# Second coupling call of a macaron block: the first layer's two outputs from three products in place of four

## The chip, the cores and the metric

The kernel runs on all 8 cores of one Trainium2 chip; each core computes one of the 8 batch items by itself, and no core waits for another. The metric is the device time in microseconds of the slowest core, and the time of a kernel is the median of its runs.

## What is computed

The input of a core is 2048 tokens of 1024 features, held as features by tokens. Two layers follow one another. Layer 0 is a half-weighted coupling network, a causal attention, and the same coupling network again; layer 1 is a half-weighted ternary feed-forward, a causal attention, and the same feed-forward. The change touches only the second coupling network of layer 0:

```python
def _twist(x):
    o_r, o_i, p_r, p_i = jnp.split(x, 4, axis=-1)
    return jnp.concatenate([p_r, -p_i, -o_r, o_i], axis=-1)
out = x                                   # x: layernorm of the residual
for _ in range(3):                        # three cycles
    tf = coupling_net(out)                # 1024 -> 1024 -> 512 -> 256 -> 1, gelu, then sigmoid
    coupling = 0.1 + adaptive_range * (0.7 * gf + 0.3 * tf - 0.5) * 2.0
    out = out + coupling * _twist(out)
```

Since the twist applied twice gives minus the identity, `out` is always a x + b twist(x), with one a and one b per token. The kernel therefore computes the first layer's two products Y1 = W1 x and Y2 = W1 twist(x) once per tile, and each of the three cycles mixes them.

## The kernel before

Tokens go in 4 tiles of 512. `u` holds the normed input of each tile in bf16 (8 chunks of 128 features), `x` the f32 residual. A cycle is numbered y = 3t + k (tile t, cycle k).

First layer. `pe_l1` (L452 to L474) makes one of 16 outputs of a tile, n = 16t + g, by 8 matmuls of 128x512: for g below 8 it is chunk g of Y1, from `u`; for g from 8 it is chunk g - 8 of Y2, from `u` and from `nub`, which holds the four chunks of the twist that carry a minus. They go round in PSUM banks 0 to 2, and VectorE copies each to bf16 in `Y0b` or `Y1b` (`dve_ev`, L712). `nub` is made by two VectorE instructions (`dve_nu`, L698 and L699). The TensorE order is written out by hand in `pe_ffn0`. Tile 0's first layer runs ahead of the cycles, with the layernorm of tile 3 between its first outputs. Tile t + 1's first layer is handed out as fillers (`pe_fill`) in the cycles of tile t: one filler of 8 matmuls behind the second layer, one behind the third, three behind the fourth (four where k = 2), so 5, 5 and 6 in the cycles of a tile. In the cycles of tile 3 the fillers are 16 blocks of the next feed-forward (`pe_fc`, L1234) instead.

A cycle. ScalarE takes the gelu of the first layer (L654; for k = 0 straight from Y, otherwise from `mix`). TensorE does the second layer (L589, 32 matmuls), filler, third layer (L600, 8), filler, fourth layer (L608, 2 matmuls), fillers. ScalarE takes the gelus L660 (4) and L667 (2) and the tanh L677. VectorE then makes the coefficients and mixes pairs of chunks (L791, L792 for k = 0; L802 to L804 for k = 1). For k = 2 it updates the residual instead: coefficients L806 to L810, products L822 and L824 over all 8 chunks, sums L827 to L831, and the f32 addition L836. In VectorE's program order `dve_nu` of tile t + 2 and the evacuation of that tile's first filler come behind the whole update of tile t.

```python
            for k in range(3):
                y = 3 * t + k
                if k == 0 and t < 3:
                    self.dve_nu(call, t + 1)
```

Around it. The layernorm of a tile is a cast L374, a mean by matmuls L325, two copies on ScalarE L358 and L359, squares L351 and L365, the mean of squares by matmuls L334, and VectorE L379, L381, L386. ScalarE sums `u` over tokens (`act_gsum`, L550), from which VectorE's L556 starts a small global network (L504 to L529) that must end before the first cycle. In y = 7 the layernorm of the next feed-forward's tile 0 is threaded in: its mean behind the first filler after the fourth layer, its mean of squares behind the third. SyncE fetches `wfcA` once the last filler's matmuls are done and `wfcB` after tile 2's update. GpSimd computes nothing in this stretch, it only issues DMAs: the weights `cn1b` once the attention's query products are done, `cn2` once the scores are done (L845), then the small weights after the attention's last value product (L415 to L418).

Of the kernel before, what the change touches and what calls it, by code (L numbers as in the profile page):

```python
# [169 lines left out]
class Kern:  # L170
# [22 lines left out]
    def alloc(self):  # L193
# [243 lines left out]
    def sp_ffn0(self, call):  # L437
        s, Q, sb = self.s, self.Q, self.sb
        if call == "a":
            for n in range(32):  # L440
                if n >= 3:
                    Q.wait_ge(*s["qsa"].ge(n - 3))
                Q.dma_start(sb["qaA"][:, n % 3], self.wsrc("wprT")[:, n]).then_inc(*s[f"qa{n % 3}"].dma(n))
            Q.wait_ge(*s["l1"].ge("a", 79))
            Q.dma_start(sb["x"][:, 3], self.tile("xT", 3)).then_inc(*s["xre"].dma())
        else:
            Q.wait_ge(*s["l1"].ge("b", 63))
            Q.dma_start(sb["wfcA"], self.wsrc("wfcq")[:, :, 0:2048]).then_inc(*s["fw"].dma("a"))
            Q.wait_ge(*s["xup"].ge("b", 2))
            Q.dma_start(sb["wfcB"], self.wsrc("wfcq")[:, :, 2048:4096]).then_inc(*s["fwB"].dma("a"))  # L450
# [24 lines left out]

    def pe_wvo(self, g):
# [65 lines left out]
    def act_gsum(self, call, t, junk):  # L542
# [4 lines left out]
        for c in range(8):  # L547
# [11 lines left out]
    def pe_ffn0(self, call):  # L559
# [16 lines left out]
        if call == "b":  # L576
            T.wait_ge(*s["pvt"].ge(3, 7))
# [45 lines left out]
    def act_ffn0(self, call):  # L623
# [10 lines left out]
        else:  # L634
            S.wait_ge(*s["radd"].ge(3, 7))
            self.ln_act1(("b", 3), sb["x"][:, 3], 7, ("b", 2))
            self.ln_act2(("b", 3))
        self.act_gsum(call, 3, sb["junk"])
        self.act_gc(call)
        for t in range(4):  # L640
            for k in range(3):
# [35 lines left out]
                S.activation(sb["tT"], self.bank(5), AF.Tanh, bias=sb["scal"][:, 1:2], scale=0.5).then_inc(*s["tz"].up(call, y))  # L677
                if call == "b" and y == 6:
# [13 lines left out]
    def dve_nu(self, call, t):  # L692
# [8 lines left out]
    def dve_ev(self, call, t, g):
        s, V, sb = self.s, self.V, self.sb
        n = 16 * t + g
        if n >= 64 and call == "b":
# [7 lines left out]
        V.tensor_copy(dst, self.bank(n % 3)).then_inc(*s["y"].up(call, n))  # L712

# [5 lines left out]
    def dve_ffn0(self, call):  # L719
# [25 lines left out]
        else:  # L745
# [463 lines left out]
    def pe_fc(self, call, t, m):  # L1209
# [662 lines left out]
```

## Time and profile before

| what | us |
|---|---|
| runs of the kernel | 2617.08, 2622.59, 2725.58 |
| median | 2622.59 |
| the profiled execution, own time | 2624.36 |
| its span on the slowest core (core 6) | 2623.2 |
| TensorE busy in the span | 2337.4 (89%) |
| VectorE busy | 1524.7 (58%) |
| ScalarE busy | 1287.0 (49%) |
| GpSimd busy | 38.2 (1%) |
| mean granted TensorE clock, core 6 | 0.968 |

The busy times are shares over stages with different limits. A matmul's own duration (379 ns for 512 columns) overlaps with its neighbours, so the pace of TensorE is read from the distance between starts. The second coupling call lies from about 735 to 1041 us of the span.

### The profile page before, as it was taken

What the parts mean: (1) busy time and instruction counts of PE and PEld (TensorE: products, weight loads), DVE (VectorE), ACT (ScalarE), POOL (GpSimd) and SP (SyncE); (2) the same over time, 40 slices, a digit from 0 to 9 for tenths busy, and PEclk for the clock granted to TensorE, in tenths of its full rate; (3) what the DMA queues carried; (4) which work ended last, traced back from release to release, by engine and by line L of the source; (5) the groups of instructions that cost most, each with busy time, mean ns of one, the idle gap of its engine ahead of it and who ended that gap; (6) DMA issues with size and microseconds to landing.
All of it is one profiled execution on the core that took longest, in us unless ns stands there. A gap on an engine that the chain in (4) does not pass through costs nothing.

```text
span 2623.2 us, 34477 instructions; the slowest of 8 cores (2597.7 to 2623.2 us)
## 1 busy us (share of the span) xinstructions
PE 2337.4 (89%) x11510; PEld 974.0 (37%) x11510; DVE 1524.7 (58%) x2377; ACT 1287.0 (49%) x1947; POOL 38.2 (1%) x64
## 2 busy tenths in 40 slices
PE   0688989988969998999999988797989989999998
PEld 0233434443424433444444322232222234444443
DVE  0567766686645778474847555445432247567583
ACT  0656635432455566252625124556778855344360
POOL 0001000000000000000000000000000000000000
PEclk9899999999989999999999989799999999999999
DMA  9156653566210011000201330111020030000000
GB/s 213 51 146 196 156 89 104 173 188 193 65 25 1 1 58 46 31 33 1 65 33 33 82 83 1 37 65 37 1 89 9 1 129 1 33 1 33 1 33 32
DMA packets 84184, 168.41 MB, mean 64 GB/s; under 512 B 7600, under 2 KB 30256, under 8 KB 84016
## 3 DMA queue, kind: packets, MB, share of 16 engines
q1 hardware_dynamic: 59024, 122.73, 14.3%
q0 software_dynamic: 22256, 43.19, 8.5%
q8 instruction: 100, 1.64, 0.3%
q10 hardware_dynamic: 2736, 0.29, 0.1%
q14 instruction: 68, 0.56, 0.1%
HBM read 165.34 MB, written 27.26 MB: 73 GB/s over the span
## 4 chain that ended last, share of the span: by engine, by line
PE 74%; DVE 8%; ACT 7%; issue 5%; DMA 5%; ACTq 1%; DVEq 0%; SPq 0%; POOLq 0%
PE ps L1260 17%; PE ps L1234 16%; PE ps L473 5%; PE ps L589 5%; PE ps L1491 4%; PE ps L1646 3%; PE ps L1662 3%; PE ps L1526 2%; PE ps L1488 2%; PE ps L949 2%; PE ps L1668 2%; ACT p L1719 2%; PE ps L325 2%; PE ps L993 1%; DMA wprq<-qo 1%
## 5 line engine op out<-in xcount | busy, mean ns | idle before, releaser
L1260 PE MATMUL ps<-h,wpr 128*128 128x512 bf16 x2048 | 449.8, 381 | 0.0
L1719 ACT ACTIVATE p<-ps,neg 128x1024 bf16<-128x1024 f32 (+1 forms) x320 | 299.2, 982 | 84.0 <-PE ps L1646 83.3
L1260 PEld LDWEIGHTS ps<-h,wpr 128*128 128x128 fp8e4 x2048 | 200.8, 98 | 246.5 <-issue 8.4
L1234 PE MATMUL ps<-u,wfcB 128*128 128x512 bf16 x1024 | 224.9, 382 | 5.2 <-ACT h L1283 5.2
L1234 PE MATMUL ps<-u,wfcA 128*128 128x512 bf16 x1024 | 223.6, 379 | 1.4 <-DMA wfcA<-wfcq 1.4
L1283 ACT ACTIVATE h<-ps 128x512 bf16<-128x512 f32 x256 | 152.3, 595 | 113.3 <-PE ps L1234 99.0
L1368 DVE SCALAR_TENSOR_TENSOR ft<-fmean,negc,ps 128x512 f32<-128x512 f32 x64 | 47.8, 747 | 250.8 <-PE ps L1260 226.6
L589 PE MATMUL ps<-h,cn 128*128 128x512 bf16 x768 | 178.9, 389 | 12.8 <-ACT h L654 12.0
L1327 DVE TENSOR_TENSOR acc<-acc,h 128x512 f32<-128x512 f32 x248 | 171.0, 690 | 28.0 <-ACT h L1283 8.5
L1332 DVE TENSOR_TENSOR acc<-acc,hsq 128x512 f32<-128x512 f32 x248 | 171.1, 690 | 1.0 <-issue 1.0
L1286 ACT ACTIVATE hsq<-h 128x512 bf16<-128x512 bf16 x256 | 161.3, 630 | 13.6 <-DVE acc L1332 5.9
L1646 PE MATMUL ps<-u,kT 64*128 64x512 bf16 (+3 forms) x640 | 116.2, 357 | 36.5 <-ACT p L1719 33.7
L1234 PEld LDWEIGHTS ps<-u,wfcB 128*128 128x128 fp8e4 x1024 | 100.5, 98 | 128.5 <-issue 9.4
L1234 PEld LDWEIGHTS ps<-u,wfcA 128*128 128x128 fp8e4 x1024 | 100.0, 98 | 122.4 <-issue 1.8
L1662 PE MATMUL ps<-p,v 128*64 128x512 bf16 (+3 forms) x640 | 121.6, 376 | 5.8 <-DVE p L1755 2.8
L589 PEld LDWEIGHTS ps<-h,cn 128*128 128x128 bf16 x768 | 74.3, 99 | 114.5 <-issue 34.6
L325 PE MATMUL ps<-u,onesd 128*128 128x512 bf16 x192 | 51.0, 414 | 72.8 <-DVE u L374 69.9
L1668 PE MATMUL ps<-p,ones 128*64 128x512 bf16 (+3 forms) x640 | 114.4, 354 | 1.0 <-DVE osum L1735 1.0
L473 PE MATMUL ps<-u,cn1a 128*128 128x512 bf16 x384 | 98.1, 390 | 18.4 <-DVE Y0a L712 8.7
L654 ACT ACTIVATE h<-mix,cn_b 128x512 bf16<-128x512 bf16 x128 | 84.9, 713 | 43.3 <-DVE mix L804 31.7
L473 PE MATMUL ps<-u,cn1b 128*128 128x512 bf16 x384 | 95.4, 386 | 1.5 <-DVE Y1b L712 1.5
L878 DVE SCALAR_TENSOR_TENSOR qo<-qs,qt,ql 128x1024 fp8e4<-128x1024 f32 x64 | 82.2, 1284 | 24.5 <-DMA wprq<-qo 14.6
(264 smaller groups left out, 3176.6 us busy)
## 6 DMA issues: line engine op xcount, KB each, us to landing
qaA<-wprT SPq DMA_DIRECT2D x32, 512.0 KB, 7.4
qaD<-wfcT POOLq DMA_DIRECT2D x32, 512.0 KB, 8.3
qs<-wfcT SPq DMA_DIRECT2D x32, 512.0 KB, 4.9
qs<-wprT SPq DMA_DIRECT2D x32, 512.0 KB, 4.9
x<-xs_a SPq DMA_DIRECT2D x7, 2048.0 KB, 9.8
x<-xT SPq DMA_DIRECT2D x5, 2048.0 KB, 38.7
wpr<-wprq SPq DMA_DIRECT2D x2, 4096.0 KB, 15.3
xs_a<-x SPq DMA_DIRECT2D x4, 2048.0 KB, 7.1
```

Source lines behind the costliest of these rows:

```text
L473: i = T.matmul(b, w[:, c, g % 8 * 128:g % 8 * 128 + 128], src, start=(c == 0), stop=(c == 7))
L589: i = T.matmul(self.bank(3 + m), sb["cn2"][:, c, m * 128:m * 128 + 128], sb["h1"][:, c, :], start=(c == 0), stop=(c == 7))
L1234: i = T.matmul(self.bank(self.fbank(call, t, m)), self.wfc(m)[:, c, :], sb["u"][:, t % 2, c, :], start=(c == 0), stop=(c == 7))
L1260: i = T.matmul(self.bank(self.fbank(call, t, 32 + m)), sb["wpr"][:, c, m * 128:m * 128 + 128], self.hx(c), start=(c == 0), stop=(c == 31))
L1283: S.activation(self.hx(m), self.bank(self.fbank(call, t, m)), AF.Gelu).then_inc(*s["h"].up(call, t, m))
L1286: own(S.activation(sb["hsq"][:, m % 2], self.hx(m), AF.Square), s["h"]).then_inc(*s["hq"].up(call, t, m))
L1327: own(V.tensor_tensor(sb["acc1"], sb["acc1"], hm, ALU.add), s["a1"]).then_inc(*s["a1"].up(call, t, m))
L1332: own(V.tensor_tensor(sb["acc2"], sb["acc2"], sb["hsq"][:, m % 2], ALU.add), s["a2"]).then_inc(*s["a2"].up(call, t, m))
L1646: m = T.matmul(self.bank(i % 2 * 2 + h, c0), sb["kT"][hp, p, kb * 128:kb * 128 + 128], self.qo(t)[hp, p, c0:], start=True, stop=True)
L1662: T.matmul(self.bank(4, c0)[hp, :], sb["v"][:, kb, p * 128 + 64 * h:p * 128 + 64 * h + 64], sb["p1"][:, i % 4, h, c0:], start=first, stop= ...
L1668: m = T.matmul(self.bank(5, c0)[hp, :], sb["ones1"][:, 0:64], sb["p1"][:, i % 4, h, c0:], start=first, stop=last)
L1719: S.activation(sb["p1"][:, i % 4, :, c0:], src[:, :, c0:], AF.Exp, bias=sb["neg1"][:, t, p:p + 1], scale=0.125).then_inc(*s["p1"].up(i))
```

## The change

The first layer's weights are cut by the half of the input that they multiply: W_lo (chunks 0 to 3) and W_hi (chunks 4 to 7). With the signed chunks of the twist, K = W_lo (u_lo + twisted u_hi), P1 = (W_hi -/+ W_lo) u_hi and P2 = (W_lo +/- W_hi) u_lo (the upper sign for the first two chunks, the lower for the others) give Y1 = K + P1 and Y2 = K - P2. A unit m of a tile is 12 matmuls (4 each for K, P1, P2) and makes chunk m of both outputs. GpSimd forms the two weight sums once; VectorE forms the input sum per tile in `nub`; ScalarE copies K from PSUM to an f32 buffer of two places, behind the gelus L660 (the unit of place 0), behind the gelus L667 (place 1) and behind the tanh L677 (place 2, for k = 0 and 1); VectorE evacuates by an addition and a subtraction. Units take the filler places 0, 1, 2 of k = 0 and k = 1 and the places 0 and 1 of k = 2; the others stay empty.

```diff
+    def pool_weights(self):
+        G.wait_ge(*s["cn1"].ge("b"))
+        for h in range(2):
+            c = slice(512 * h, 512 * h + 512)
+            G.tensor_tensor(w3[:, 0:2, c], w[:, 0:2, c], w[:, 4:6, c], ALU.add).then_inc(*f.up(h, 0))
+            G.tensor_tensor(w3[:, 2:4, c], w[:, 2:4, c], w[:, 6:8, c], ALU.subtract).then_inc(*f.up(h, 1))
+            own(G.tensor_tensor(w[:, 4:6, c], w[:, 4:6, c], w[:, 0:2, c], ALU.subtract), f).then_inc(*f.up(h, 2))
+            G.tensor_tensor(w[:, 6:8, c], w[:, 6:8, c], w[:, 2:4, c], ALU.add).then_inc(*f.up(h))
...
     def pool_ffn0(self, call):
...
+            G.wait_ge(*s["qout"].ge(63))
+            self.pool_weights()
             G.wait_ge(*s["pv"].ge(3, 7))
...
     def sp_ffn0(self, call):
...
-            Q.wait_ge(*s["l1"].ge("b", 63))
+            Q.wait_ge(*s["y"].ge("b", 63))
             Q.dma_start(sb["wfcA"], self.wsrc("wfcq")[:, :, 0:2048]).then_inc(*s["fw"].dma("a"))
...
+    def pe_l1b(self, t, m):
+        n, o = 16 * t + m, 3 * (m % 2) if t == 0 else 0
+        col = slice(m * 128, m * 128 + 128)
+        if t == 0 and m == 0:
+            T.wait_ge(*s["gw"].ge(m // 4))
+            T.wait_ge(*s["exp"].ge(39))
+        if t == 0 and m == 1:
+            T.wait_ge(*s["pvt"].ge(3, 7))
+        if t == 0 and m == 4:
+            T.wait_ge(*s["gw"].ge(1))
+        if m == 0:
+            T.wait_ge(*s["lnu"].ge(("b", t)))
+            T.wait_ge(*s["nu"].ge("b", t))
+        if t == 0 and m >= 2:
+            T.wait_ge(*s["y"].ge("b", n + 6))
+        elif t:
+            T.wait_ge(*s["y"].ge("b", n + 7 if m else n - 1))
+        for c in range(4):
+            i = T.matmul(self.bank(o), w[:, c, col], nu[:, c, :], start=(c == 0), stop=(c == 3))
+        i.then_inc(*s["l1k"].up(t, m))
+        for c in range(4):
+            i = T.matmul(self.bank(o + 1), w[:, 4 + c, col], u[:, 4 + c, :], start=(c == 0), stop=(c == 3))
+        i.then_inc(*s["l1"].up("b", n))
+        for c in range(4):
+            i = T.matmul(self.bank(o + 2), w3[:, c, col], u[:, c, :], start=(c == 0), stop=(c == 3))
+        i.then_inc(*s["l1"].up("b", n + 8))
...
+    def unit(self, g):
+        k, j = min(g // 5, 2), g - 5 * min(g // 5, 2)
+        return 3 * k + j if j < 3 and 3 * k + j < 8 else None
...
+    def act_k1(self, t, m):
+        S.wait_ge(*s["l1k"].ge(t, m))
+        if t or m >= 2:
+            S.wait_ge(*s["y"].ge("b", 16 * t + m + 6 if m >= 2 else 16 * t - 2 + m))
+        S.activation(sb["k1"][:, m % 2, :], self.bank(3 * (m % 2) if t == 0 else 0), AF.Identity).then_inc(*s["k1"].up(t, m))
...
     def act_ffn0(self, call):
...
-            self.ln_act1(("b", 3), sb["x"][:, 3], 7, ("b", 2))
+            self.ln_act0(("b", 3), sb["x"][:, 3], ("b", 2))
+            self.act_k1(0, 0)
+            self.ln_act1c(("b", 3), 7, ("b", 2))
+            self.act_k1(0, 1)
+            self.ln_act1b(("b", 3), sb["x"][:, 3])
+            self.act_k1(0, 2)
             self.ln_act2(("b", 3))
-        self.act_gsum(call, 3, sb["junk"])
+            for m in range(3, 7):
+                self.act_k1(0, m)
+                self.act_gsum(call, 3, sb["junk"], (2 * m - 6, 2 * m - 5))
+            self.act_k1(0, 7)
...
+                b3 = call == "b" and t < 3
+                if b3:
+                    self.act_k1(t + 1, 3 * k)
...
+                if b3:
+                    self.act_k1(t + 1, 3 * k + 1)
...
+                if b3 and k < 2:
+                    self.act_k1(t + 1, 3 * k + 2)
...
     def dve_nu(self, call, t):
...
+        if call == "b":
+            V.tensor_tensor(nu[:, 0:2, :], u[:, 0:2, :], u[:, 4:6, :], ALU.add).then_inc(*s["nu"].up(call, t, 0))
+            V.tensor_tensor(nu[:, 2:4, :], u[:, 2:4, :], u[:, 6:8, :], ALU.subtract).then_inc(*s["nu"].up(call, t))
+            return
...
+    def dve_evb(self, t, m):
+        k1 = sb["k1"][:, m % 2, :]
+        V.wait_ge(*s["k1"].ge(t, m))
+        V.wait_ge(*s["l1"].ge("b", n))
+        V.tensor_tensor(Y[:, m, :], k1, self.bank(o + 1), ALU.add).then_inc(*s["y"].up("b", n))
+        V.wait_ge(*s["l1"].ge("b", n + 8))
+        V.tensor_tensor(Y[:, m + 8, :], k1, self.bank(o + 2), ALU.subtract).then_inc(*s["y"].up("b", n + 8))
```

In `pe_ffn0` the loop over the 16 outputs of tile 0 becomes a loop over 8 units, with the mean of the layernorm of tile 3 behind unit 0 and its mean of squares behind unit 1; `dve_ffn0` and `pe_fc` follow (L379 and L381 of that layernorm behind unit 1's evacuation, L386 behind unit 2's; the feed-forward's first block waits for the last evacuation). Tile 0's units use two sets of three PSUM banks in turn; the units of tiles 1 to 3 all use banks 0 to 2, and each waits until the unit before it is evacuated whole.

## Rows read from the trace of the kernel before

**Rows 1.** Busy time by window, tile 1's cycles (us, busy and count by engine, clock, DMA):

```profile
841.00:897.00 56.00, 55.42 (x255) 24.54 (x254) 39.40 (x55) 28.62 (x46) 0.00 (x0) 1.00 0.00 1
```

**Rows 2.** Timeline of TensorE through tile 0's cycles (start, duration, instruction, count):

```profile
798.15 1.89 PE L473 MATMUL ps<-u,cn1b 128*128 128x512 bf16 x8
...
803.76 5.34 PE L473 MATMUL ps<-u,cn1b 128*128 128x512 bf16 x24
...
808.94 7.07 PE L589 MATMUL ps<-h,cn 128*128 128x512 bf16 x32
...
815.85 1.89 PE L473 MATMUL ps<-u,cn1b 128*128 128x512 bf16 x8
...
821.46 2.32 PE L473 MATMUL ps<-u,cn1b 128*128 128x512 bf16 x10
...
827.25 7.68 PE L589 MATMUL ps<-h,cn 128*128 128x512 bf16 x32 [0.45 <-ACT h L654]
...
834.76 0.60 PE L473 MATMUL ps<-u,cn1b 128*128 128x512 bf16 x2
...
840.38 0.59 PE L473 MATMUL ps<-u,cn1b 128*128 128x512 bf16 x2
...
847.28 2.97 PE L589 MATMUL ps<-h,cn 128*128 128x512 bf16 x13
```

**Rows 3.** Timeline of ScalarE, the first gelus after three ends of the fourth layer:

```profile
806.90 2.66 ACT L654 ACTIVATE h<-mix,cn_b 128x512 bf16<-128x512 bf16 x4 [2.14 <-DVE mix L792]
...
826.39 1.33 ACT L654 ACTIVATE h<-mix,cn_b 128x512 bf16<-128x512 bf16 x2 [3.93 <-DVE mix L804]
...
841.28 4.99 ACT L654 ACTIVATE h<-Y1b,cn_b 128x512 bf16<-128x512 bf16 x8
```

**Rows 4.** Timeline of VectorE, the end of tile 0's update and what follows it:

```profile
853.45 4.42 DVE L836 TENSOR_TENSOR x<-x,Y0b 128x4096 f32<-128x4096 f32 x1
...
857.79 0.42 DVE L698 TENSOR_SCALAR nub<-u 128x1024 bf16<-128x1024 bf16 x1
```

**Rows 5.** Timeline, instructions of the shapes that the change adds:

```profile
690.36 0.69 DVE L1155 TENSOR_TENSOR pt<-ps,rv 128x512 bf16<-128x512 f32 x1 [0.51 <-PE ps L993]
...
754.43 0.58 ACT L359 ACTIVATE var<-ps 128x512 f32<-128x512 f32 x1
...
850.26 0.68 DVE L827 TENSOR_TENSOR Y0b<-Y0b 128x1024 bf16<-128x1024 bf16 x1
```

**Rows 6.** Windows (clock third from the right) and timeline behind idle stretches of TensorE:

```profile
746.00:750.00 4.00, 3.64 (x10) 1.36 (x11) 1.41 (x3) 3.72 (x12) 0.00 (x0) 0.57 0.54 70
...
746.36 3.39 PE L325 MATMUL ps<-u,onesd 128*128 128x512 bf16 x8 [7.77 <-DVE u L374]
...
197.22 7.07 PE L589 MATMUL ps<-h,cn 128*128 128x512 bf16 x32 [2.43 <-ACT h L654]
```

**Rows 7.** The chain of waits, tile 0's first layer behind the layernorm:

```profile
759.11 22.77 PE ps L473 x96
```

**Rows 8.** Timeline of VectorE at both ends of tile 0's first layer:

```profile
743.26 0.42 DVE L698 TENSOR_SCALAR nub<-u 128x1024 bf16<-128x1024 bf16 x1
...
782.58 0.20 DVE L556 TENSOR_REDUCE gx<-gacc 128x8 f32<-128x32 f32 x1
```

**Rows 9.** Timeline of TensorE in y = 7:

```profile
938.15 0.60 PE L473 MATMUL ps<-u,cn1b 128*128 128x512 bf16 x2
...
941.60 1.03 PE L334 MATMUL ps<-sq,onesd 128*128 128x512 bf16 x4
```

**Rows 10.** Timeline of ScalarE in y = 9:

```profile
977.78 0.60 ACT L1283 ACTIVATE h<-ps 128x512 bf16<-128x512 f32 x1 [2.42 <-DVE x L836]
```

**Rows 11.** GpSimd and VectorE at the end of the scores, and a group of GpSimd's issues:

```profile
682.59 2.97 POOL L845 DMA_DIRECT2D cn<-cn_w  x1 [57.64 <-PE ps L969]
682.79 7.06 DVE L374 CAST u<-x 128x4096 bf16<-128x4096 f32 x3
...
L415 POOL DMA_DIRECT2D gc<-gc_w x2 | 1.8, 888 | 50.5 <-PE ps L993 50.5
```

More of the change, by code:

```diff
@@ L254, in alloc @@
         at("nub", [128, 4, 512], BF16, so)
+        at("cn1s", [128, 4, 1024], BF16, so + 4 * K)
+        at("k1", [128, 2, 512], F32, so + 12 * K)
         at("cn2", [128, 8, 512], BF16, so + 64 * K)
@@ L474, in pe_l1 @@
         i.then_inc(*s["l1"].up(call, n))
+    def pe_l1b(self, t, m):
+        s, T, sb = self.s, self.T, self.sb
+        u, w, nu, w3 = sb["u"][:, t], sb["cn1b"], sb["nub"], sb["cn1s"]
+        n, o = 16 * t + m, 3 * (m % 2) if t == 0 else 0
[23 more added lines that the diff above has]
+        i.then_inc(*s["l1"].up("b", n + 8))
     def pe_wvo(self, g):
@@ L486, in pe_wvo @@
         i.then_inc(*s["l1"].up("a", n))
+    def unit(self, g):
+        k, j = min(g // 5, 2), g - 5 * min(g // 5, 2)
+        return 3 * k + j if j < 3 and 3 * k + j < 8 else None
     def pe_fill(self, call, t, g):
+        if call == "b" and t < 3:
+            if self.unit(g) is not None:
+                self.pe_l1b(t + 1, self.unit(g))
+            return
         if t < 3:
@@ L540, in dve_coef, with act_gsum @@
         V.wait_ge(f.sem, f.n)
-    def act_gsum(self, call, t, junk):
+    def act_k1(self, t, m):
+        s, S, sb = self.s, self.S, self.sb
+        S.wait_ge(*s["l1k"].ge(t, m))
+        if t or m >= 2:
+            S.wait_ge(*s["y"].ge("b", 16 * t + m + 6 if m >= 2 else 16 * t - 2 + m))
+        S.activation(sb["k1"][:, m % 2, :], self.bank(3 * (m % 2) if t == 0 else 0), AF.Identity).then_inc(*s["k1"].up(t, m))
+    def act_gsum(self, call, t, junk, chunks=range(8)):
         s, S, sb = self.s, self.S, self.sb
@@ L546, in act_gsum @@
         g = s["gacc"]
-        for c in range(8):
+        for c in chunks:
             if c % nj == 0 and g.n:
@@ L564, in pe_ffn0 @@
             self.ln_e2(("a", 0), 7)
-        for g in range(16):
+        for m in range(8 if call == "b" else 0):
+            self.pe_l1b(0, m)
+            if m == 0:
+                T.wait_ge(*s["lnvar"].ge(("b", 2)))
+                self.ln_mean(("b", 3), sb["u"][:, 3], 7)
+            if m == 1:
+                self.ln_e2(("b", 3), 7)
+        for g in range(16 if call == "a" else 0):
             self.pe_l1(call, 0, g)
-            t = g // 4 + 1 if call == "a" else 3
-            if (call == "a" and g < 12) or (call == "b" and g < 4):
+            t = g // 4 + 1
+            if g < 12:
                 if g % 4 == 1:
@@ L707, in dve_ev @@
             return self.dve_fc("a", 0, g)
+        if call == "b":
+            m = self.unit(g)
+            return self.dve_evb(t, m) if m is not None else None
         if g == 0 and t >= 2:
@@ L712, in dve_ev @@
         V.tensor_copy(dst, self.bank(n % 3)).then_inc(*s["y"].up(call, n))
+    def dve_evb(self, t, m):
+        s, V, sb = self.s, self.V, self.sb
+        n, o = 16 * t + m, 3 * (m % 2) if t == 0 else 0
+        Y = sb[f"Y{t % 2}b"]
+        if m == 0 and t >= 2:
+            V.wait_ge(*s["xup"].ge("b", t - 2))
+        k1 = sb["k1"][:, m % 2, :]
[4 more added lines that the diff above has]
+        V.tensor_tensor(Y[:, m + 8, :], k1, self.bank(o + 2), ALU.subtract).then_inc(*s["y"].up("b", n + 8))
     def dve_q(self, n):
@@ L749, in dve_ffn0 @@
             self.ln_cast(("b", 3), x[:, 3], u[:, 3])
-            for g in range(16):
-                self.dve_ev("b", 0, g)
-                if g == 3:
+            for m in range(8):
+                self.dve_evb(0, m)
+                if m == 1:
                     self.ln_dve1(("b", 3), u[:, 3], 7)
-                if g == 5:
+                if m == 2:
                     self.ln_dve2(("b", 3), u[:, 3])
```

9 lines of the change are left out of this document (7 added, 2 removed), and 2 rows, old and new, of the table SIGS.

## The prediction

> **What bounds the kernel now.** I read four views in this order. First the busy time by window: through tile 1's cycles, 56.0 us from second layer to second layer, TensorE is busy 55.42 us at full clock [rows 1]. So its work sets the pace there: 3 cycles of 42 matmuls and 16 outputs of 8, 254 matmuls. The 24 fillers in the second row of [rows 2] take 808.94 - 803.76 = 5.18 us, 0.216 us each, and 254 x 0.216 = 54.9 us.
>
> Second the TensorE timeline [rows 2], since the saving of matmuls counts only where TensorE has no other wait close behind. I call E the end of a cycle's second layer (first filler's start) and Z the end of its fourth layer. E to Z is 803.76 - 798.15 = 5.61 us in y = 0, the same in y = 1 (821.46 - 815.85) and y = 2. Z to the next second layer is 5.18 us in y = 0, 5.79 in y = 1 (with 0.45 idle) and 6.90 in y = 2.
>
> Third ScalarE: how soon could the next second layer start with nothing in between? TensorE started 0.86 us behind the first gelu where it stood waiting (827.25 [rows 2], its gelu at 826.39 [rows 3], that is Z + 4.93). In y = 0 the first gelu comes at 806.90, so 807.76 = Z + 4.0; in y = 2, where the gelu needs no mix, at 841.28, so 842.14 = Z + 1.76 [rows 3]. The fillers hide just this.
>
> Fourth VectorE at a tile's end [rows 4]: from Z = 840.38 the residual addition starts at Z + 13.1, and `nub` of tile 2 is begun at 857.79, Z + 17.4. Before, that was harmless: `nub` is wanted by the ninth output only.
>
> **The change part by part.** Matmuls: 4 tiles x 16 x 8 = 512 become 4 x 8 x 12 = 384. 128 x 0.216 = 27.6 us less work on TensorE, 6.9 per tile. A unit takes 12 x 0.216 = 2.6 us.
>
> Copies of K: 32 on ScalarE. The nearest row is 0.58 us (0.5 apart when in a row) for a PSUM read to f32 [rows 5]; between 0.5 and 0.7. Evacuation: still 16 VectorE instructions a tile, now with an f32 and a PSUM operand; nearest row 0.69 us, 0.61 apart [rows 5], and the old copy cost the same. So nothing is gained or lost in that count. `nub` becomes two additions of 0.68 [rows 5] in place of two of 0.42, +0.5 us.
>
> E to Z in a cycle with two units. Unit a runs to E + 2.6; ScalarE's four gelus end at E + 2.0, K's copy at E + 2.6, the two evacuations at E + 3.95. Third layer to E + 4.33, so unit b starts without a wait, to E + 6.92, and Z = E + 7.35. That is +1.74 against 5.61: the two 12-matmul units are longer than two 8-matmul fillers, and they stand ahead of the fourth layer. Unit b is evacuated at E + 7.7 (K's copy waits behind two gelus), so unit c waits 0.4 and ends at Z + 3.0.
>
> Z to the next second layer: y = 0 is now set by the mix, Z + 4.0 in place of 5.18: -1.18, so with the above +0.6 for the cycle. k = 1 was already set by it, Z + 5.79 stays: +1.7 in y = 1 and y = 4. k = 2 has no filler left, Z + 1.76 in place of 6.90: -5.14, with +1.74 it is -3.4, in y = 2 and y = 5. So in the middle cycles the saved matmuls turn into idle time (2.8 us in k = 1), and only the tile's boundary gains.
>
> Then the new wait. In y = 3 and y = 6 the first unit begins with K, and K reads `nub`. TensorE is there at Z + 1.76 + 6.91 = Z + 8.7. VectorE must first end the update of the last tile: 17.4 us [rows 4] less the four evacuations between (4 x 0.6) = Z + 15.0 to 15.2, then two additions, 1.3: Z + 16.5. TensorE waits 7.9 us; behind it wait the third layer, gelus, tanh and mix, since all are in one order. Behind an idle stretch of that length (7.77 us) the trace shows a granted clock of 0.57 of full speed, which is mostly the lower level, 1.2 GHz, and 8 matmuls in 3.39 us, 0.43 each [rows 6]. From those 8 to the unit's whole 12 at 0.43 in place of 0.216 cost 1.7 to 2.6, I take 2.1. With the +0.6 of k = 0: 7.9 + 2.1 + 0.6 = +10.6, twice.
>
> y = 7: E to Z +1.7, but the mean and the mean of squares of the next layernorm no longer have two fillers between them (941.60 - 938.15 = 3.45 us [rows 9], of which the two ScalarE copies between need some 1.4): -2.05. Sum -0.3. y = 8: +1.7 up to Z. From there to tile 3's first tanh the chain goes over VectorE: ScalarE's gelu L1283 waits for tile 2's residual addition [rows 10], and that comes four evacuations sooner: -2.4. `wfcA` is asked for one evacuation later but arrives at about Z + 8.5, before its reader. From y = 9 on nothing differs.
>
> Tile 0's first layer. Unit 0 needs `nub`, which starts at 743.26 [rows 8] and now ends at 744.6; two outputs that ran before 739 fall in ScalarE's time of sums until 752 and cost nothing there. What ends last is the layernorm of tile 3, whose ScalarE part has one copy of K more ahead: +0.5. From there 96 matmuls in 22.77 us [rows 7] become 72: -5.2. Bank waits don't bind: with two sets of banks each unit is evacuated 1.3 us before its set is wanted. The reduction at 782.58 [rows 8] comes 4.7 sooner.
>
> GpSimd's sums: behind the scores' end and the DMA issue L845, so from 685.6 [rows 11]; four must be done by 744.6, 14.6 us each. No row shows a GpSimd addition. From below 0.69 us, VectorE's price for one; from above, a DMA issue of 2.97 us, the longest GpSimd row. All eight would end between 691 and 709: hidden. But L845 took 2.97 us beside VectorE's casts where its like (L415) took 0.88, so the two engines hinder each other. VectorE's cast, its L379 and its additions L1157 stand in the attention's last tile, ahead of TensorE's means. Between 0 (only GpSimd gives way) and 3 such instructions x 2.97 = 9 us; I take 2, nearer to the bottom, since 0.69 is the row of the same operation. The Trainium skill (SBUF — State Buffer, "Who interferes with whom") says that a VectorE instruction with two SBUF inputs and a GpSimd instruction that reads SBUF exclude one another for a whole instruction. By its GPSIMD Engine Reference (3.1, 2.6 cycles an element at 1.2 GHz) one sum would take an estimated 2.2 us and each of the chain's three would lose up to that, 6.6 us in place of 2; by the trace no size can be given.
>
> A last term: in k = 1 TensorE now idles 2.8 us, and behind 2.43 us of idle time 32 matmuls still went at full pace, 7.07 us [rows 6]; 0 to 4, I take 0.4 for both.
>
> Sum: -4.7 + 0.6 + 2 x 1.7 - 2 x 3.4 + 2 x 10.6 - 0.3 + 1.7 - 2.4 + 0.4 + 2.0 = +15.1 us. The profiled execution took 2624.4 us (span 2623.2), so 2639.5; the median of the runs is 1.8 lower, so 2637.7 us, 0.6% slower.
>
> **The rivals.**
> 1. The gaps are filled after all and the work alone counts: 2622.6 - 27.6 = 2595. For it speaks the 55.42 of 56.0 us [rows 1]; against it that the fillers hid a chain (the first gelu at Z + 3.1 and Z + 4.9 [rows 3]) that stays. 3%.
> 2. VectorE's update is not what the first unit waits for (faster than before): `nub` ready when TensorE comes. That takes 20 us off the sum: 2617.7. It decides as soon as wait and cold clock together fall under 2.5 us a tile instead of 10. Against it is VectorE's program order, with some 14 us of coefficients, products and the addition [rows 4] that the change leaves as they are. 8%.
> 3. VectorE loses to GpSimd's sums at each meeting on the chain: 2637.7 + 7 = 2645. For it, L845's stretch; against it, the short time of eight instructions. 15%.
> 4. The 2.8 us gaps of y = 1 and y = 4 also halve the clock, and the second layer behind them, paced by the mix at 1.9 us for 8 matmuls, would go at 3.4 for two of four steps: 2 x 3 more, 2643. 11%.
> 5. GpSimd's sums are not ready at 744.6, at 25 us each it would be 785.6: +41, 2679. No row is near it. 2%.
>
> **How the numbers follow.** My forecast has 61%, with its own range 2630 to 2645. The range goes down to 2617, to take in rival 2, and up to 2654: both ends of GpSimd's term (-2, +7), cold clock (3 to 5 us more), and the price of a copy. Under 2617 lies rival 1, above it rival 5. What a measurement of this kernel can tell from no change is about 2%, 52 us. The whole work taken away is 27.6 us, so faster by that much has 1%, slower by that much (rival 5) 3%, and within it 96%.
>
> **What would show it.** Right, if TensorE has an idle time of 7 to 8 us ahead of K in y = 3 and y = 6, released by VectorE's `nub`, with the granted clock near a half behind it; if E to Z is 7.3 us, Z to the second layer 4.0, 5.8 and 1.8; if the reduction L556 comes some 3 to 5 us sooner; and if a tile takes about 65 us in place of 56. Wrong, if `nub` is there before TensorE, if units wait for ScalarE's copies by more than 0.4 us, if table loads appear around the copies, or if VectorE's instructions between 685 and 717 start several us later than before.

## The result, and the profile after

The changed kernel takes 2643.5 us (median of 4 runs), the kernel before took 2620.5 us (median of 4): ratio 1.0092 [1.0072, 1.0112], so it is slower by 19 to 29 us, under 1.2% and well clear of no change. In some executions of either kernel the cores of one die run slower (one of the four here took 2962.7 us); all ratios and intervals below leave these out, the medians do not. The forecast was +15.1 us, in a range of -6 to +31. The profiled execution has a span of 2642.4 us on its slowest core, core 5.

The clearest way through the two traces is a list of marks: the last tile's scores end (first row `ps<-P,ones` of TensorE), `nub` of tile 0 begins, the global reduction starts, then S, E and Z of each cycle (starts of the second layer, end of the second layer, end of the fourth), up to the first `wfcB` block. From the scores' end to that block it is 344.8 us before and 369.9 after, +25.1, and from the Z of y = 9 on 46.2 and 46.1. So the difference lies between. Where the stretch begins differs from core to core and from execution to execution, whatever the kernel (681.88 us on the core shown before, 675.90 on the one after), and so spans of single executions compare worse than the stretch does. Over all eight cores of the two profiled executions the stretch takes 342.8 to 348.3 us before (middle value 343.6) and 367.9 to 370.1 after (368.4). By piece, on the slowest cores:

| from one mark to the next | before | after | measured | forecast |
|---|---|---|---|---|
| scores' end to `nub` | 61.38 | 72.90 | +11.5 | +2.0 |
| `nub` to the global reduction | 39.32 | 32.26 | -7.1 | -4.7 |
| y = 0, S to S | 20.18 | 20.65 | +0.5 | +0.6 |
| y = 1 and y = 4, S to S, each | 18.31, 18.32 | 20.03, 20.04 | +1.7 | +1.7 (+0.2 of clock) |
| y = 2 and y = 5, S to S | 20.03, 20.03 | 16.61, 16.89 | -3.4, -3.1 | -3.4 |
| y = 3 and y = 6, S to S | 17.70, 17.70 | 28.61, 29.36 | +10.9, +11.7 | +10.6 |
| y = 7 from E, to y = 8 | 17.12 | 17.42 | +0.3 | -0.3 |
| y = 8 to Z | 12.81 | 14.54 | +1.7 | +1.7 |
| Z of y = 8 to Z of y = 9 | 22.61 | 21.31 | -1.3 | -2.4 |

Most of the pieces came within 1 us of the forecast. The term that failed is the first. Over the eight cores it is 61.3 to 62.1 us before and 71.0 to 73.1 after, +9.7 by the middle values, and the second, `nub` to the reduction, is 37.8 to 39.3 before (38.0) and 32.3 after, -5.7.

Windows of core 5 of the changed kernel (busy us and instructions of each engine, granted clock, DMA share, GB/s):

```profile
675.90:748.80 72.90, 47.70 (x195) 19.37 (x192) 44.57 (x31) 28.16 (x51) 27.27 (x13) 0.83 0.19 27
827.94:835.45 7.51, 7.38 (x32) 2.90 (x33) 5.92 (x10) 4.86 (x8) 0.00 (x0) 1.00 0.00 0
859.75:864.34 4.59, 4.59 (x12) 1.63 (x13) 0.69 (x1) 0.60 (x1) 0.00 (x0) 0.55 0.00 0
984.20:990.30 6.10, 6.10 (x15) 2.17 (x16) 6.00 (x6) 4.15 (x7) 0.00 (x0) 0.51 0.31 120
```

And of the kernel before, core 6, the first stretch and the start of the 96 matmuls of [rows 7]:

```profile
681.88:743.26 61.38, 46.04 (x211) 19.63 (x208) 33.53 (x30) 28.17 (x51) 6.07 (x5) 0.94 0.21 31
759.11:765.00 5.89, 5.89 (x19) 2.20 (x18) 1.68 (x3) 1.35 (x2) 0.00 (x0) 0.66 0.01 3
```

In the first stretch ScalarE is as busy as before, but VectorE is busy for 44.57 us in place of 33.53 with one instruction more. The 11 us are not an idle time, they stand inside VectorE's own instructions. Timeline of VectorE there, changed kernel:

```profile
676.80 15.30 DVE L376 CAST u<-x 128x4096 bf16<-128x4096 f32 x3
692.03 0.68 DVE L1261 TENSOR_TENSOR pt<-ps,rv 128x512 bf16<-128x512 f32 x1
692.74 1.90 DVE L1263 TENSOR_TENSOR x<-x,pt 128x512 f32<-128x512 f32 x1
...
699.09 2.36 DVE L1263 TENSOR_TENSOR x<-x,pt 128x512 f32<-128x512 f32 x1
701.37 2.28 DVE L381 TENSOR_TENSOR u<-u,mub 128x4096 bf16<-128x4096 bf16 x1
```

and of GpSimd:

```profile
677.49 2.14 POOL L416 TENSOR_TENSOR cn1s<-cn1b 128x1024 bf16<-128x1024 bf16 x1
679.58 2.12 POOL L417 TENSOR_TENSOR cn1s<-cn1b 128x1024 bf16<-128x1024 bf16 x1
681.77 4.05 POOL L418 TENSOR_TENSOR cn1b<-cn1b 128x1024 bf16<-128x1024 bf16 x1
685.79 4.17 POOL L419 TENSOR_TENSOR cn1b<-cn1b 128x1024 bf16<-128x1024 bf16 x1
689.92 4.17 POOL L416 TENSOR_TENSOR cn1s<-cn1b 128x1024 bf16<-128x1024 bf16 x1
694.05 2.58 POOL L417 TENSOR_TENSOR cn1s<-cn1b 128x1024 bf16<-128x1024 bf16 x1
```

The three casts of 7.06 us in [rows 11] take 15.30 (7.05, 4.21 and 4.20): their own 7.06 and the four sums that end in that time, of 2.12 each, make 15.5, as if one engine stood still while the other worked; the f32 additions of the attention (0.69 us where nothing disturbs them) take 1.90 and 2.36. Of GpSimd's sums the first two keep their 2.14 and 2.12 beside the longest of the casts, the next three take 4.05 to 4.17: both engines stretch. The one VectorE instruction that keeps its time, L1261 with 0.68, has an operand in PSUM and one in SBUF. The L381 at 701.37, behind the last sum (698.78, 2.12 us), has its 2.28 again.

TensorE of the changed kernel, the cycles y = 1 to y = 3, y = 6 and y = 9 (idle time before the group and its releaser in brackets):

```profile
827.94 7.67 PE L658 MATMUL ps<-h,cn 128*128 128x512 bf16 x32 [2.37 <-ACT h L733]
835.45 1.03 PE L513 MATMUL ps<-nub,cn1b 128*128 128x512 bf16 x4
...
842.36 0.59 PE L677 MATMUL ps<-h,w4r 128*128 128x512 bf16 x2
844.55 7.07 PE L658 MATMUL ps<-h,cn 128*128 128x512 bf16 x32 [1.59 <-ACT h L733]
859.75 1.87 PE L513 MATMUL ps<-nub,cn1b 128*128 128x512 bf16 x4 [8.13 <-DVE nub L786]
861.41 1.91 PE L516 MATMUL ps<-u,cn1b 128*128 128x512 bf16 x4
863.12 1.39 PE L519 MATMUL ps<-u,cn1s 128*128 128x512 bf16 x4
864.34 1.89 PE L669 MATMUL ps<-h,cn 128*128 128x512 bf16 x8
...
868.66 0.59 PE L677 MATMUL ps<-h,w4r 128*128 128x512 bf16 x2
869.76 1.02 PE L513 MATMUL ps<-nub,cn1b 128*128 128x512 bf16 x4 [0.51 <-DVE Y0b L818]
...
925.44 1.86 PE L513 MATMUL ps<-nub,cn1b 128*128 128x512 bf16 x4 [8.28 <-DVE nub L786]
...
984.20 8.04 PE L658 MATMUL ps<-h,cn 128*128 128x512 bf16 x23 [5.71 <-ACT h L733]
```

From E = 835.45 to Z = 842.36 + 0.43 it is 7.34 us (forecast 7.35); in [rows 2] it was 5.61. From there to the next second layer it is 844.55 - 842.79 = 1.76, as forecast. Then K of tile 2's first unit waits 8.13 us for `nub`, in y = 6 8.28 (forecast 7.9). By the window of 859.75 the granted clock is 0.55 of full speed behind it, mostly the lower level of 1.2 GHz, and the 12 matmuls of the unit take 4.59 us in place of 2.59: 2.0 us lost, forecast 2.1 (1.6 in y = 6, 925.44 to 929.62). In y = 6 the time from Z to the next second layer is 5.09 us, 1.0 more than in y = 3; why is not shown. Behind the shorter gap of 2.37 us the clock stayed at 1.00 (window of 827.94). Unit c waits 0.51 us, forecast 0.4.

### The profile page after: what moved, and what is told of

Its sections match the earlier page's. It is cut to its first block, busy times and chain, and to the rows that moved or that the text cites. A ratio compares the mean times of both kernels' runs of the same rounds, so it can differ in the third digit from the quotient of the medians.

```text
span 2642.4 us, 34329 instructions; the slowest of 8 cores (2625.0 to 2642.4 us)
## 1 busy us (share of the span) xinstructions
PE 2324.6 (88%) x11382; PEld 963.8 (36%) x11382; DVE 1539.5 (58%) x2377; ACT 1304.4 (49%) x1979; POOL 59.5 (2%) x72
## 4 chain that ended last, share of the span: by engine, by line
PE 72%; DVE 10%; ACT 7%; issue 6%; DMA 4%; ACTq 1%; DVEq 0%; SPq 0%; POOLq 0%
PE ps L1366 17%; PE ps L1340 16%; PE ps L658 5%; PE ps L1597 4%; PE ps L1752 3%; PE ps L1768 3%; PE ps L1632 2%; PE ps L1594 2%; PE ps L1055 2%; PE ps L1774 2%; ACT p L1825 2%; PE ps L327 2%; PE ps L489 2%; PE ps L1099 1%; PE ps L669 1%
## 5 line engine op out<-in xcount | busy, mean ns | idle before, releaser
L489 PE MATMUL ps<-u,cn1a 128*128 128x512 bf16 x384 | 98.0, 389 | 15.1 <-DVE Y1a L805 5.5
L336 PE MATMUL ps<-sq,onesd 128*128 128x512 bf16 x192 | 57.1, 402 | 42.4 <-ACT sq L367 27.8
L1752 PEld LDWEIGHTS ps<-u,kT 64*128 64x128 bf16 x640 | 33.6, 93 | 166.5 <-issue 166.3
## 6 DMA issues: line engine op xcount, KB each, us to landing
wpr<-wprq SPq DMA_DIRECT2D x2, 4096.0 KB, 15.5
```

The lines of the kernel that those rows point to most:

```text
L489: i = T.matmul(b, w[:, c, g % 8 * 128:g % 8 * 128 + 128], src, start=(c == 0), stop=(c == 7))
L1752: m = T.matmul(self.bank(i % 2 * 2 + h, c0), sb["kT"][hp, p, kb * 128:kb * 128 + 128], self.qo(t)[hp, p, c0:], start=True, stop=True)
```

## The experiments

The theory behind what follows: (1) the 11.5 us of the first stretch are GpSimd's sums and VectorE's instructions hindering each other; (2) y = 3 and y = 6 lose 11 us each by `nub`'s place in VectorE's order, and some of that by the clock; (3) behind `nub`, the residual update itself is the next wait. Rivals: that the removed outputs or their time slot make the first stretch longer, that the copies of K do, and that `nub` alone is what tile 2 and 3 wait for.

**b_sums: the kernel before, with GpSimd's sums alone.** They go to buffers that nothing reads.

```diff
+            G.wait_ge(*s["qout"].ge(63))
+            self.pool_weights()
             G.wait_ge(*s["pv"].ge(3, 7))
```

> The kernel before, with the eight GpSimd sums of the change alone, at the place where the change has them (behind the last threshold piece and the scores), written to buffers that nothing reads; nothing else of the change is in it. Theory: the sums and VectorE's two-input instructions and casts exclude one another, and that made 11.5 us of the change (from the scores' end to VectorE's nub instruction 72.9 us in place of 61.4). Then this kernel is 8 to 12 us slower than before, ratio 1.003 to 1.0045, its three casts L374 together take about 15 us in place of 7.1, and the additions to x at the first two value products 1.9 to 2.4 us in place of 0.69. Rival, that the 11.5 us came from elsewhere (the core's own pace, the new wait for nub): casts may stretch but the nub instruction comes at most 3 us later, ratio 0.999 to 1.001.

Ratio to before 1.0036 [1.0023, 1.0048]. From the scores' end to `nub` 71.04 us on the slowest core, +9.7 on the kernel before. Over the eight cores it is 71.0 to 73.1 us, the same range as in the changed kernel, so the whole loss of this piece comes with the sums, without any other part of the change. The whole stretch is 355.9 us on the slowest core, +11.1: y = 9 is 3.5 us longer there, since its filler waits 3.29 us for the weights `wfcA` (1.37 in the kernel before) and the matmuls behind that wait are slow. Over the eight cores the stretch is +10.3 by the middle values. VectorE of b_sums:

```profile
678.40 15.30 DVE L376 CAST u<-x 128x4096 bf16<-128x4096 f32 x3
693.63 0.68 DVE L1171 TENSOR_TENSOR pt<-ps,rv 128x512 bf16<-128x512 f32 x1
694.34 1.90 DVE L1173 TENSOR_TENSOR x<-x,pt 128x512 f32<-128x512 f32 x1
...
700.89 4.20 DVE L381 TENSOR_TENSOR u<-u,mub 128x4096 bf16<-128x4096 bf16 x1
```

The same 15.30 for the casts; here the last sum (700.50, 2.45 us) also meets the bf16 subtraction L381, 4.20 in place of 2.28.

**a_vsums: the changed kernel, the eight sums on VectorE,** ahead of the attention's last value product, where VectorE has time.

```diff
-            G.wait_ge(*s["qout"].ge(63))
-            self.pool_weights()
...
             for m in range(8):
+                if t == 3 and m == 7:
+                    self.dve_weights()
                 V.wait_ge(*s["pv"].ge(t, m))
```

> The changed kernel with the eight weight sums on VectorE in place of GpSimd, in the stretch in which VectorE stands idle (10.9 us ahead of the last value product of the first attention's last tile); 8 x 0.61 = 4.9 us there. Theory (GpSimd and VectorE exclude one another): with no sum on GpSimd the stretch from the scores' end to nub is 61.4 to 62 us again, so 11 us less than the changed kernel, ratio to before 1.004 to 1.006. Rival (GpSimd's part of the loss is only what holding the sums back gave, 9 us, the rest is the core's pace): 63.5 us or more.

Ratio 1.0053 [1.0040, 1.0065] in place of 1.0092. The first stretch is 61.65 us (61.3 to 62.1 over the eight cores, the range of the kernel before), and the whole 359.2, 10.6 less than after. The timeline has the casts back and one sum at 0.69, the price of [rows 5], a third of GpSimd's 2.12:

```profile
678.48 7.06 DVE L376 CAST u<-x 128x4096 bf16<-128x4096 f32 x3
...
719.58 0.69 DVE L416 TENSOR_TENSOR cn1s<-cn1b 128x1024 bf16<-128x1024 bf16 x1
```

With b_sums this settles theory (1) from both sides: the sums alone bring the loss, and with the sums on VectorE it is gone while all the rest of the change stays.

**a_late: the sums stay on GpSimd, later,** behind tile 1's `u`, where VectorE has less to do.

```diff
             G.wait_ge(*s["qout"].ge(63))
+            G.wait_ge(*s["lnu"].ge(("b", 1)))
             self.pool_weights()
```

> The changed kernel with the GpSimd sums held back until the layernorm of tile 1 of the second coupling call is done (one more wait on GpSimd's queue). VectorE then has one idle stretch of about 11 us, and the sums (2.1 us each alone, 17 in all) meet few of its instructions. Theory: 8 to 11 us come back, 2632 to 2636, ratio to before 1.0045 to 1.006. Rival, that the sums now delay VectorE's L381 and L388 of the next layernorm or the small weights' DMAs behind them on GpSimd's queue: nothing or less than 4 us back.

Ratio 1.0068 [1.0046, 1.0090]; the first stretch is 63.76 us, the whole 360.9, 9.0 less than after. The stretch came as expected; the ratio was to be 1.0045 to 1.006 and its middle value missed that, though the interval reaches down to 1.0046. GpSimd's sums now take 2.12 to 2.62; the last one still meets L381, with 4.20 us for it. It is the overlap that costs, not the sums.

**a_again: the changed kernel itself** in a second session, to have the measure's own spread.

> The changed kernel itself, as the base on this chip for the others: ratio to before 1.007 to 1.011. By stretches: scores' end to the nub instruction 72.9 us, nub to the reduction L618 32.3, a wait of 8.1 and 8.3 us ahead of K in y = 3 and y = 6.

Ratio 1.0098 [1.0083, 1.0114], whole stretch 369.85 us, as in the first profile.

**a_nu: the additions for `nub` early,** behind the coefficients of the tile's last cycle, ahead of the products.

```diff
-                if k == 0 and t < 3:
+                if k == 0 and t < (3 if call == "a" else 1):
                     self.dve_nu(call, t + 1)
...
+                    if call == "b" and t < 2:
+                        self.dve_nu("b", t + 2)
                     self.dve_ev(call, t + 1, 12)
```

> The changed kernel with the two nub additions of tiles 2 and 3 moved ahead of the long instructions of the tile's update, behind its coefficients. Theory: the wait of 8.1 and 8.3 us ahead of K in y = 3 and y = 6 goes, and the half clock behind it, 20 us; but the first unit can be evacuated only behind the whole update (about 17 us behind the fourth layer's end, now with the additions in it), and the second unit waits for that, so a wait of some 4 us stands in front of the second unit's K. Net 11 to 14 us back, ratio to before 1.003 to 1.005. Rival, that nub was only the last of several equal waits (evacuation, ScalarE's copy): less than 4 us back, ratio 1.0075 or more. A second rival, that the evacuation costs nothing: 20 us back, ratio 1.001 to 1.002.

Ratio 1.0074 [1.0056, 1.0092], whole stretch 363.9. The expectation missed: 11 to 14 us were to come back and 5.9 did. Unit 0 no longer waits, the next one does. TensorE and VectorE of a_nu:

```profile
852.01 1.03 PE L513 MATMUL ps<-nub,cn1b 128*128 128x512 bf16 x4
...
854.61 1.89 PE L669 MATMUL ps<-h,cn 128*128 128x512 bf16 x8
861.53 1.86 PE L513 MATMUL ps<-nub,cn1b 128*128 128x512 bf16 x4 [5.04 <-DVE Y0b L818]
```

```profile
855.44 4.42 DVE L944 TENSOR_TENSOR x<-x,Y0b 128x4096 f32<-128x4096 f32 x1
860.10 0.69 DVE L816 TENSOR_TENSOR Y0b<-k,ps 128x512 bf16<-128x512 f32 x1 [0.24 <-DVE x L944]
```

Unit 1 needs unit 0's banks free; its evacuation writes `Y0b`, which holds the products of the residual update, so it stands behind the f32 addition L944. And behind 5.04 us of idle time the lower clock is there again, 1.86 us for four matmuls. So `nub` was the first of two waits on the same update, and taking it away leaves the second with its own cold clock: theory (3).

**a_split: as a_nu and a_late, and the addition cut in two,** its first chunk ahead of unit 0's evacuation, the other seven behind.

```diff
+                    if call == "b" and t < 2:
+                        V.tensor_tensor(xt[:, 0:1], xt[:, 0:1], m1[:, 0:1], ALU.add).then_inc(*up.up(call, t, 6))
+                        self.dve_evb(t + 2, 0, True)
+                        V.tensor_tensor(xt[:, 1:8], xt[:, 1:8], m1[:, 1:8], ALU.add).then_inc(*s["xup"].up(call, t))
+                    else:
+                        V.tensor_tensor(xt, xt, m1, ALU.add).then_inc(*s["xup"].up(call, t))
```

> The changed kernel with both edits (sums late, nub early), and in addition the residual addition of tiles 0 and 1 cut in chunk 0 and chunks 1 to 7, with the evacuation of the next but one tile's unit 0 between them. Theory: 9 us from the sums, 12 from nub, 3 for each of two tiles from the earlier evacuation, against 24 us lost: 2614 to 2624, ratio 0.998 to 1.001, so about as fast as before. If the tile is bound by something else then (VectorE's total, the chain of gelus and mixes), it stays above 1.003.

Ratio 1.0020 [1.0005, 1.0035], whole stretch 347.6. The wait of unit 1 is 1.31 us, S to Z of y = 3 15.7 us in place of 24.5 (12.5 in the kernel before). What is left is behind Z: the seven chunks take 3.88 us and push the coefficients out, 6.5 us to the next second layer in place of 4.1.

**a_spread: sums on VectorE, early `nub`, and the addition in eight pieces,** each just ahead of the evacuation that needs its chunk.

```diff
+        if t >= 2:
+            up, xm = s["upw"], sb["x"][:, t - 2, m, :]
+            V.wait_ge(up.sem, up.n)
+            V.tensor_tensor(xm, xm, Y[:, m, :], ALU.add).then_inc(*(s["xup"].up("b", t - 2) if m == 7 else up.up("b", t - 2, 10 + m)))
```

> The changed kernel with the sums on VectorE, the nub additions ahead of the tile's long instructions, and the residual addition of tiles 0 and 1 cut into 8 pieces, each just ahead of the evacuation that needs its chunk of the buffer. Theory: over the version with the split addition (347.6 us from the scores' end to the first block of wfcB, before 344.8) it saves 2.5 us at the sums and about 2 us a tile, so 340 to 343 us in that stretch, ratio to before 0.997 to 1.000. Rival (the chain of gelus, mixes and copies with two units ahead of the fourth layer costs what the fewer matmuls give): 345 us or more, ratio 1.001 or more.

Ratio 0.9994 [0.9984, 1.0004], whole stretch 341.9 us. In a further session:

> The version with sums on VectorE, early nub and the cut residual addition once more, as the base on this chip: ratio to before 0.998 to 1.001, scores' end to the first wfcB block 341.9 us.

Ratio 0.9993 [0.9979, 1.0007], 342.5 us. So all the loss is gone, and the kernel is as fast as before the change, not faster to a degree that these runs resolve: 27.6 us less work on TensorE, and 2.3 to 2.9 us less in the stretch on the slowest cores (0.7 by the middle values of the eight cores, 342.9 beside 343.6).

**a_warm: the changed kernel, with 32 matmuls that nothing reads in each wait for `nub`,** so that TensorE is not idle.

```diff
+            if t >= 2:
+                T.wait_ge(*s["tg"].ge("b"))
+                for i in range(32):
+                    T.matmul(self.bank(7), w[:, i % 8, col], u[:, i % 8, :], start=True, stop=True)
             T.wait_ge(*s["nu"].ge("b", t))
```

> The changed kernel with 32 more matmuls on TensorE, whose results nothing reads, in the two waits for nub (y = 3 and y = 6; about 6.9 of the 8.1 us). It tells the wait from the half clock behind it. Theory: the wait stays (K starts where it did), and the unit behind it takes 2.6 us in place of 4.6, so about 2 us less for each of two tiles: fourth layer's end of y = 3 7.3 us behind K's start in place of 9.3; 3.5 to 4.5 us back in all, ratio lower by 0.0015. Rival (the slow unit is an effect of something other than the idle time): no change in the unit's time.

TensorE of a_warm:

```profile
860.40 7.07 PE L510 MATMUL ps<-u,cn1b 128*128 128x512 bf16 x32
868.70 1.02 PE L517 MATMUL ps<-nub,cn1b 128*128 128x512 bf16 x4 [1.23 <-DVE nub L790]
869.56 1.03 PE L520 MATMUL ps<-u,cn1b 128*128 128x512 bf16 x4
```

The unit behind the wait goes at full pace, and S to Z of y = 3 and y = 6 is 22.54 us in both, 2.0 and 1.7 less: the clock's share of the loss, at the size forecast. The time does not show it: 1.0104 [1.0089, 1.0119], beside 1.0098 for the changed kernel in the same session. The expected gain of 3.5 to 4.5 us, 0.15%, is at the edge of what these intervals resolve, and the middle values differ the other way. The traces do show it, and smaller. From `nub` to the end of the stretch all eight cores of a_again take 297.0 to 298.0 us and all eight of a_warm 292.9 to 295.4, 2.2 less by the middle values: part of the 3.7 is lost again further on, in y = 5, whose second layer takes 8.59 us on the slowest core in place of 7.51. The slowest core of the profiled a_warm entered the stretch at 686.02 us, that of a_again at 681.88, and that alone would hide a gain of this size in the device time. So the mechanism and a gain of some 2 us in the stretch are shown, a gain in the time of the kernel is not.

**a_hold: a_spread, with P2 of each cycle's second unit (y = 7 excepted) moved behind the fourth layer** into a PSUM bank of its own (bank 7). It attacks the term that is left, E to Z: P2 is wanted by nothing before the mix. The same edit also loosens the bank waits: K, P1 and P2 of a unit each wait for their own bank only, where all of the unit waited for both evacuations of the one before.

```diff
+        if self.held(t, m):
+            return
...
+            if g == 5 * k + 2 and self.held(t + 1, 3 * k + 1):
+                self.pe_p2(t + 1, 3 * k + 1)
             if self.unit(g) is not None:
```

> The same with the last third (P2) of each cycle's second unit moved behind the fourth layer (8 of 9 cycles; y = 7 keeps it), into PSUM bank 7, evacuated behind the mixes; and with bank waits of their own for K (the copy), P1 and P2. Theory: what the cycles lose to before is the length of the two 12-matmul units ahead of the fourth layer (7.33 in place of 5.61 us), while the time behind it is set by tanh, mix and gelu and holds idle time. Then each such cycle has 6.47 us there and the time behind stays 4.0, 5.8 and 1.8: 8 x 0.86 = 6.9 us back, stretch 335 us, ratio to before 0.996 to 0.998. Rival (VectorE, which now evacuates one instruction later beside the mixes, or the copies bound the cycle): stretch 339 us or more, ratio as for the base.

Ratio 0.9966 [0.9953, 0.9978], 2615.5 us beside 2625.2: about 9 us faster than the kernel before, and 28 to 32 us below the two medians of the changed one (2643.5 and 2647.1). The stretch is 335.9 us, 8.9 less than before; over the eight cores it is 333.1 to 335.9, each of them below the 342.8 of the fastest core of the kernel before. The comparison with the changed kernel is one across sessions. TensorE of a_hold, tile 0's second cycle:

```profile
810.86 1.03 PE L533 MATMUL ps<-u,cn1b 128*128 128x512 bf16 x4
811.72 0.59 PE L703 MATMUL ps<-h,w4r 128*128 128x512 bf16 x2
812.15 1.03 PE L500 MATMUL ps<-u,cn1s 128*128 128x512 bf16 x4
```

The four matmuls L500 stand behind the fourth layer and fill a gap that was idle. E to Z is 6.47 us in y = 0, 1, 2, 4, 5 and 8, in place of 7.34, and 7.07 in y = 3 and y = 6; y = 7 keeps the old order and its 7.33. Z to the next second layer is unchanged in y = 0, 1 and 2 (4.0, 5.8, 1.8). The 0.86 us per cycle are the held four matmuls (4 x 0.216); in y = 3 and y = 6, where unit 1 also waits, the looser bank waits have a part in the fall from 8.81 to 7.07, and no run tells the two edits apart.

## Why the prediction was right and where it failed

The direction was right, the size was 15 where some 24 were measured (25.1 in the stretch). One term alone was 9.5 us too small on the slowest cores (7.7 by the middle values of the eight), and the other misses nearly cancel: -2.4 in tile 0's first layer, +1.1 at the end, +1.4 in y = 3 and y = 6 together, +0.6 in y = 7. The text put what a measurement can tell at 2%; the intervals here are 0.1 to 0.2% wide on either side, so a forecast of 0.6% could be tested.

- **GpSimd's sums: this is the step that failed.** The text chose 2.0 us "nearer to the bottom, since 0.69 is the row of the same operation". That row is another engine's: GpSimd takes 2.12 for it, 17 us for eight without disturbance, and where the sums met the casts and the f32 additions the times of the two engines added up. The bound from above, "3 such instructions x 2.97 = 9 us", fell short too: it took each of VectorE's instructions to meet one sum once. The three casts alone went from 7.06 to 15.30 (+8.2), and the two additions gained 1.2 and 1.7; together 11.1, the whole rise in VectorE's busy time. The row that spoke for it was there: L845 at 2.97 us beside the casts in [rows 11], three times the 0.88 of its like, is an instruction that computes nothing. The text's own sign of being wrong came true here, VectorE's instructions between 685 and 717 several us later: the first f32 addition comes 9.2 us behind the scores' end before (L1157 at 691.08) and 16.8 after. The Trainium skill (SBUF — State Buffer, "Who interferes with whom") says that a VectorE instruction with two SBUF inputs and a GpSimd instruction that reads SBUF exclude one another, and that a cast can do the same, in a mode in which it takes both of VectorE's port pairs. By that rule, the trace agrees: L1263 (1.90 and 2.36), the casts and, in b_sums, L381 (4.20) were held, and L1261, with one operand in PSUM, was not (0.68). The sum's estimate of 2.2 us by the Trainium skill's GPSIMD Engine Reference (3.1) is 2.12 in the trace; the rule's 6.6 us in all were counted as three meetings, and 11.1 / 2.12 is a little over five. (685.6 to 744.6 leaves 14.75 us for each of four sums, not 14.6; nothing rests on it.)
- **Rival 3, GpSimd meets VectorE, is what happened,** at 11.5 us for the sums where it had 9: it gave 2645, beside 2643.5 measured, so at 15% it had too small a chance. That the totals agree to 1.5 us is in part luck, since its 9 was short of 11.5 and the other misses nearly cancel.
- **Tile 0's first layer, -4.7: measured -7.1.** The count of matmuls was right (24 x 0.216 = 5.2). Missed was that in the kernel before these 96 began at a clock of 0.66 (window of 759.11) and took 22.77 us for 20.7 of work, while the 72 of the changed kernel ran at full pace from the start, in 15.5. The rest of the difference is this 2.0, and the 0.5 us that the text gave to one more copy of K did not appear: from `nub` to these matmuls it is 15.85 us before and 15.76 after. The clock's part is that of one core, though. In the same execution of the kernel before, five of the eight cores take 37.8 to 38.0 us from `nub` to the reduction and three 39.3, and against the middle value of 38.0 the piece is -5.7, 1.0 off the forecast.
- **The copies of K, the evacuations, E to Z and Z to S: right in y = 0 to 2** (7.34 for 7.35; 4.01, 5.79 and 1.76 for 4.0, 5.79 and 1.76). In y = 7 the time behind Z fell by 1.4 us, from 11.50 to 10.09, where the text took off 2.05. The saved 27.6 us became idle time, as argued: in the cycle, the fillers had hidden a chain of gelu, mix and tanh that stays as long as it was.
- **`nub` in y = 3 and y = 6: right,** 8.13 and 8.28 us of wait and 2.0 and 1.6 of clock (the text's own terms, Z + 16.5 less Z + 8.7, give 7.8, not 7.9). What the prediction called nub's wait was two waits, though; the second was hidden behind the first. a_nu showed it. Rival 2 put 20 us on `nub` being in time; a_nu made it so and gave back 5.9.
- **Short gaps halve the clock (rival 4, and +0.4): not in the changed kernel.** Behind 2.37 us of idle time the clock was 1.00. In a_spread and a_hold the second layers of y = 2 and y = 5 took 8.59 us in place of 7.51, that of y = 2 at a clock of 0.80 in both, in a_hold behind 2.18 us. So the rival's mechanism exists, at a third of its price. It does not follow from the gap alone: in a_spread_again, the same kernel as a_spread, the second layer of y = 2 took 7.51 us behind the same 2.37 us. Which gaps it falls on was not settled.
- **Z of y = 8 to Z of y = 9, -2.4: measured -1.3.** The second layer of y = 9 did start 2.7 us sooner, but behind 5.71 us of idle time it ran at 0.51 (window of 984.20) and took 9.82 us to its end in place of 6.9 at full pace. The kernel before lost 1.37 us at this place to a wait for `wfcA`, which is gone, so on balance 1.4 of the 2.7 was taken back. The prediction had priced cold clock at one place and not here.

## What to carry to other kernels

Work that is taken off the busiest engine is a gain only where nothing else fills the same time: ask what the removed instructions were hiding, and price the chain that is left. Put no streaming SBUF work on GpSimd beside VectorE's long SBUF instructions for being "idle": here it cost VectorE 11 us, and the same work on VectorE itself in a gap cost 0.3 us in a_vsums and at most 0.7 in the variants built on it. Where an early operand was late-bound before (here `nub`, and then a buffer shared with the residual update), look for the second wait behind the first; all of them had to go, and the held product added, before fewer matmuls became less time.

## What the runs showed of the hardware that was not expected

- VectorE's cast of 128x4096 f32 to bf16, with a single input, was stretched by GpSimd's sums from 2.35 us (a third of 7.06) to 7.05, 4.21 and 4.20, and a sum of GpSimd from 2.12 to 4.17. While they overlap, about the sum of both engines' undisturbed times is what passes (15.5 for 15.30).
- The VectorE addition with one operand in PSUM kept its 0.68 us beside them.
- VectorE with a busy share of 61% in a stretch (44.57 of 72.90 us) was still what made it longer by 11 us: the extra time sits inside busy instructions, and no view of waits names GpSimd.
- Idle times of 4.9 to 8.3 us brought the clock down wherever they stand in these traces, but not for equally long: behind the same 5.71 us ahead of y = 9 it was 0.51 over the next 6.1 us in the changed kernel and 0.73 over the next 5.1 in a_spread, whose second layer took 8.2 us in place of 9.8. It is not the kernel that decides: in the one profiled execution of the changed kernel four cores took 9.8 us there and four 8.2, all behind 5.71 us. Shorter gaps went either way. Mean of squares of tile 3's layernorm, TensorE of the kernel before, with the 96 matmuls behind it at 0.66:

```profile
755.26 1.02 PE L334 MATMUL ps<-sq,onesd 128*128 128x512 bf16 x4 [2.05 <-ACT var L359]
757.15 1.96 PE L334 MATMUL ps<-sq,onesd 128*128 128x512 bf16 x4 [0.87 <-ACT sq L365]
```

and of the changed kernel, with full pace behind it:

```profile
761.29 1.02 PE L336 MATMUL ps<-sq,onesd 128*128 128x512 bf16 x4 [1.85 <-ACT var L361]
763.19 0.59 PE L336 MATMUL ps<-sq,onesd 128*128 128x512 bf16 x2 [0.87 <-ACT sq L367]
764.13 0.59 PE L336 MATMUL ps<-sq,onesd 128*128 128x512 bf16 x2 [0.35 <-ACT sq L367]
764.56 1.02 PE L513 MATMUL ps<-nub,cn1b 128*128 128x512 bf16 x4
```

Nearly the same gaps, and 2 us apart in cost. On five of the eight cores of the kernel before the piece from `nub` to the reduction is 1.3 us or more shorter than on this one (37.8 to 38.0 us beside 39.3). Why is open; no run here tells it.
